# Moving VectorE's choice, residual update and v copy in a two-expert macaron block

### What is the reference?

```python
x = x + 0.5 * ffn(layernorm(x), ...)
x = x + attn(layernorm(x), ...)        # attn(y) = causal_attention(layernorm(y)) @ wo + y
x = x + 0.5 * ffn(layernorm(x), ...)

def ffn(h):                            # sequence of 16, batch 256, width 128
    q, k, v = split(ln1(h) @ qkv_weight.T)       # 16 heads of 8, 8 kv heads, each used twice
    h = h + causal_attention(q, k, v) @ proj_weight.T
    z = ln2(h)
    p, expert = top_k(softmax(z @ router_weight), 2)          # of 8 experts
    p = p / sum(p)
    # each expert takes up to 1280 tokens, in the order of the tokens
    return h + sum(p * gelu(z @ w1[expert]) @ w2[expert])     # hidden width 512
```

### Which lines change?

- `choose` is called at the end of steps 11, 15 and 17 of VectorE's loop, where it stood after the product of q and k; TensorE's `rank` and ScalarE's `exp_gap` and `keep_rows` go to the start of steps 12 and 16, and for the third batch behind the loop.
- `X = 0.5 * H2 + X`, one instruction of 128 x 4096 ahead of the experts, becomes eight of 128 x 512, each behind one of the first eight chunks of the last two experts.
- VectorE copies v from PSUM in all three projections, where ScalarE did.
- In the attention projection each set of part buffers has a semaphore which its stores raise themselves. SP no longer waits for the stores to land before it raises one and issues loads, except once, ahead of the first load.

```diff
                     if i < S:
                         qk_product(i)
-                    due(CHOOSE, i, lambda k: choose(choice_chain, k))
-                    due(PLACE, i, lambda k: find_places(choice_chain, k))
+                    due(RANK, i, lambda k: find_places(choice_chain, k))
...
                     if 0 <= i - 2 < S:
                         normalise(i - 2)
+                    due(CHOOSE, i, lambda k: choose(choice_chain, k))
...
                 for i in range(S + 2):                       # TensorE
+                    due(RANK, i, rank)
                     if i < S:
                         reduce_heads(i)
...
-                    if i >= S:
-                        due(CHOOSE, i, rank)
...
                         to_columns(i)
-                        due(CHOOSE, i, rank)
...
                 project(S - 2)
+                rank(BATCHES - 3)
                 route(BATCHES - 2)
...
                 for i in range(S + 2):                       # ScalarE
+                    due(RANK, i, exp_gap)
+                    due(RANK, i, keep_rows)
...
-                    due(CHOOSE, i, exp_gap)
-                    due(CHOOSE, i, keep_rows)
...
                 copy_projected(S - 2)
+                exp_gap(BATCHES - 3)
+                keep_rows(BATCHES - 3)
...
-                dve.scalar_tensor_tensor(X[:, :, :], H2[:, :, :], 0.5, X[:, :, :], ALU.mult, ALU.add)
                 scale(0, 0)
...
                     keep(NPAIR - 1, q)
+                    if q < 8:
+                        a, b = q * NT // 8, (q + 1) * NT // 8
+                        dve.scalar_tensor_tensor(X[:, a:b, :], H2[:, a:b, :], 0.5, X[:, a:b, :], ALU.mult, ALU.add)\
+                           .then_inc(x_halved, 1)
...
                                 sp.dma_start(...,
-                                             parts[w][u][:, :, b * B:(b + 1) * B]).then_inc(s_, 16)
-                        if wait:
-                            sp.wait_ge(q_out, n * 32 + 32)
-                            sp.wait_ge(k_out, n * 32 + 32)
-                            sp.sem_inc(parts_out, 1)
+                                             parts[w][u][:, :, b * B:(b + 1) * B]).then_inc(parts_out[u], 16)
...
                     for n in range(1, G - 1):
                         send(n // 2, n % 2)
-                        at, third = At(0, (n - 1) // 3), (n - 1) % 3
-                        load(sp, at, (third,))
-                    send(G // 2 - 1, 1, wait=False)
+                        if n == 1:
+                            sp.wait_ge(parts_out[0], CREDIT + 64)
+                        load(sp, At(0, (n - 1) // 3), ((n - 1) % 3,))
+                    send(G // 2 - 1, 1)
+                    for u in range(2):
+                        sp.wait_ge(parts_out[u], CREDIT + 64 * G // 2)
...
                         ins.then_inc(rest_ready, 1)           # VectorE; alike behind keep_k in the feed-forward halves
+                        dve.wait_ge(v_ps, done(n))
+                        dve.tensor_copy(V[:, bass.ds(n * 4, 4), :], pv[u][:, :].rearrange("p (k f) -> p k f", k=4))\
+                           .then_inc(v_copied, 1)
...
                     def high_parts(n, u):
                         act.wait_ge(qk_ps, done(n))
-                        act.wait_ge(parts_out, done(n - 2))
+                        act.wait_ge(parts_out[u], done(32 * (n - u) - 1))
...
-                        act.wait_ge(v_ps, done(n))
-                        act.activation(V[:, bass.ds(n * 4, 4), :],
-                                       pv[u][:, :].rearrange("p (k f) -> p k f", k=4), ACT.Copy)\
-                           .then_inc(v_copied, 1)
```

More of the change, by code:

```diff
@@ L453, in ffn_half @@
             pz2, plog = st_ps[1][:, 0, :], st_ps[1][:, 1, :]
-            NORM, CHOOSE, PLACE = (10, 14, 16), (11, 15, 17), (12, 16)
+            NORM, CHOOSE, RANK = (10, 14, 16), (11, 15, 17), (12, 16)
             assert all(n == b // HALVES + 4 for n, (_, b) in zip(NORM, BATCH)) and BATCHES == len(NORM) + 2
@@ L804, in ffn_half @@
             ye_out = [sm(f"ye_out{u}") for u in range(2)]
-            counted, gate_own = sm("counted"), sm("gate_own")
+            counted, gate_own, x_halved = sm("counted"), sm("gate_own"), sm("x_halved")
             xeT_ps, xeT_ready, h_ps, h_ready, y2_ps, y2_copied, ye_free, at_ready = credited = [sm(n) for n in (
@@ L983, in collect_vector @@
                 chain = Chain(dve, own2)
+                dve.wait_ge(x_halved, 8)
                 if not last:
@@ L1157, in attention_half @@
             z_ready, zT_ps, zT_ready, qk_ps, hi_ready, rest_ready, mid_ready, lo_ready, v_ps, v_copied, \
-                parts_out = credited = [sm(n) for n in (
+                parts_out0, parts_out1 = credited = [sm(n) for n in (
                     "z_ready", "zT_ps", "zT_ready", "qk_ps", "hi_ready", "rest_ready", "mid_ready", "lo_ready",
-                    "v_ps", "v_copied", "parts_out")]
-            coef, q_out, k_out, counted_groups = sm("coef"), sm("q_out"), sm("k_out"), sm("counted_groups")
+                    "v_ps", "v_copied", "parts_out0", "parts_out1")]
+            parts_out = [parts_out0, parts_out1]
+            coef, counted_groups = sm("coef"), sm("counted_groups")
             ln_own = sm("ln_own")
@@ L1169, in _, with send @@
                         sp.sem_inc(c, CREDIT)
-                    def send(i, u, wait=True):
+                    def send(i, u):
                         n = i * 2 + u
                         sp.wait_ge(lo_ready, done(n))
-                        for w, (dst, s_) in enumerate(((q_parts, q_out), (k_parts, k_out))):
+                        for w, dst in enumerate((q_parts, k_parts)):
                             for b in range(2):
-                                sp.dma_start(dst[bass.ds(i * 4 + (2 * u + b), 1), :, :, :]
-                                             .rearrange("a c f t -> f (a c) t"),
-                                             parts[w][u][:, :, b * B:(b + 1) * B]).then_inc(s_, 16)
-                        if wait:
-                            sp.wait_ge(q_out, n * 32 + 32)
-                            sp.wait_ge(k_out, n * 32 + 32)
-                            sp.sem_inc(parts_out, 1)
+                                sp.dma_start(dst[bass.ds(n * 2 + b, 1), :, :, :].rearrange("a c f t -> f (a c) t"),
+                                             parts[w][u][:, :, b * B:(b + 1) * B]).then_inc(parts_out[u], 16)
                     send(0, 0)
@@ L1280, in high_parts @@
                         ins.then_inc(hi_ready, 1)
[L1281 to L1284, removed]
                         act.wait_ge(rest_ready, done(n))
@@ L1356, in sequence @@
                             send_maxima(at.next())
-                    sp.wait_ge(q_out, G * 32)
-                    sp.wait_ge(k_out, G * 32)
                     send_maxima(At(0, 0))
```

### What did one profiled run look like?

How to read it: one execution, slowest core, us unless ns; L and a number is a source line. 1 busy time by engine, 2 the same in 40 slices (tenths; PEclk the granted TensorE clock), 3 DMA queues, 4 the chain that set the end, 5 groups by cost and what they waited for, 6 DMA issues and landing times. The chain is left out here.

```text
span 1166.6 us, 22773 instructions
## 1 busy us (share of the span) xinstructions
PE 874.2 (75%) x6923; PEld 680.9 (58%) x6923; DVE 787.4 (67%) x2385; ACT 420.4 (36%) x796; POOL 462.5 (40%) x500
## 2 busy tenths in 40 slices
PE   2876778429999904679999999687676852999991
PEld 1544556419999902346666666354354641999991
DVE  5489799525555576668888888448969952555554
ACT  1834232212222202525555555483423221222220
POOL 1000287644555581424333333200018765455551
PEclk9978778759999966959999999797877775999996
DMA  8997011012332241531111111000001101233226
GB/s 145 175 239 189 9 33 58 27 40 84 88 86 64 70 144 28 166 106 58 57 56 56 56 56 31 2 0 1 1 8 33 54 17 44 79 87 81 66 70 216
DMA packets 116882, 83.96 MB, mean 72 GB/s; under 512 B 18286, under 2 KB 106070, under 8 KB 115280
## 3 DMA queue, kind: packets, MB, share of 16 engines
q1 hardware_dynamic: 98400, 66.08, 22.4%
q0 software_dynamic: 9216, 12.40, 3.4%
q10 hardware_dynamic: 9200, 4.66, 1.5%
HBM read 42.74 MB, written 46.73 MB: 77 GB/s over the span
## 5 line engine op out<-in xcount | busy, mean ns | idle before, releaser
L701 POOL DMA_INDIRECT queue<-Z,put_at x128 | 174.7, 1365 | 311.8 <-DVE put_at L492 275.8
L964 POOL DMA_INDIRECT answers<-prodQ,answer_at x160 | 156.4, 978 | 171.5 <-DVE prodQ L940 126.0
L899 ACT ACTIVATE prodQ<-pair 128x1024 f32<-128x1024 f32 x80 | 81.9, 1024 | 261.4 <-PE pair L861 261.4
L861 PE MATMUL pair<-prodQ 128*128 128x256 f32 x640 | 159.0, 393 | 2.8 <-ACT prodQ L899 1.5
L871 PE MATMUL bank<-prodQ 128*128 128x128 f32 x1280 | 155.7, 275 | 0.0
L1147 DVE TENSOR_REDUCE kT<-bank 128x3 f32<-128x384 f32 x256 | 134.9, 553 | 30.2 <-PE bank L1139 23.8
L871 PEld LDWEIGHTS bank<-prodQ 128*128 128x128 f32 x1280 | 149.3, 192 | 0.1
L1385 POOL TENSOR_SCALAR_AFFINE_SELECT prodV<-prodV 128x512 f32<-128x512 f32 x128 | 81.5, 637 | 140.9 <-ACT prodV L1510 140.7
L908 DVE TENSOR_SCALAR prodQ<-bank,lnp 128x256 f32<-128x256 f32 x80 | 43.5, 544 | 138.3 <-PE bank L850 138.3
L861 PEld LDWEIGHTS pair<-prodQ 128*128 128x128 f32 x640 | 119.9, 198 | 18.2 <-ACT prodQ L899 2.3
L1510 ACT ACTIVATE prodV<-pair 128x768 f32<-128x768 f32 x128 | 103.4, 810 | 56.6 <-PE pair L1412 56.4
(11 more groups left out here) (198 smaller groups left out, 1739.1 us busy)
## 6 DMA issues: line engine op xcount, KB each, us to landing
queue<-blank SPq DMA_DIRECT2D x2, 5280.0 KB, 36.2
prodQ<-queue SPq DMA_DIRECT2D x80, 132.0 KB, 2.5
answers<-blank SPq DMA_DIRECT2D x2, 4096.0 KB, 29.6
prodQ<-in_L_ffn_moe_w_dram SPq DMA_DIRECT2D x32, 256.0 KB, 3.0
prodQ<-q_parts SPq DMA_DIRECT2D x33, 128.0 KB
V<-answers SPq DMA_DIRECT2D x16, 256.0 KB, 6.9
kT<-answers ACTq DMA_DIRECT2D x16, 256.0 KB, 7.9
q_parts<-kT SPq DMA_DIRECT2D x16, 192.0 KB, 2.5
```

The source lines that it names most:

```text
L701: pool.indirect_dma_start(queue, bass.IndirectOffsetOnAxis(ap=put_at[:, j, k:k + 1], axis=0), Z2[:, j, :], None, bounds_check=E * CAP - 1, ...
L861: ins = pe.matmul(st_ps[b][:, :, :].rearrange("p a c -> p (a c)")[:, f * CH:(f + 1) * CH], w1s[u][:, f * P:(f + 1) * P], xeT[b], start=Tru ...
L899: act.activation(hidden[q % 2].rearrange("p a b -> p (a b)"), st_ps[q % 2][:, :, :].rearrange("p a c -> p (a c)"), ACT.Gelu).then_inc(h_re ...
L964: pool.indirect_dma_start(answers, bass.IndirectOffsetOnAxis(ap=answer_at[q % NCH][:, a:a + 1], axis=0), ye[q % 2][:, a * D:(a + 1) * D], ...
```

### How fast was the old version?

| what | value |
|---|---|
| median time | 1169.25 us |
| the profiled execution: its own time / its span | 1168.34 / 1166.6 us |
| mean granted TensorE clock | 0.859 |
| busy: PE / DVE / ACT / POOL | 75% / 67% / 36% / 40% |
| routing loop of the second half, 803 to 940 us: DVE / PE busy | 122.66 / 96.05 us of 137 |
| end of routing, 940 to 985 us: POOL / PE / DVE busy | 29.79 / 13.23 / 17.46 us of 45 |
| experts of the second half, 985 to 1138 us: PE / DVE busy | 151.47 / 83.53 us of 153 |
| first work of TensorE in the experts, second half | 985.12 us |
| attention projection, 449 to 499 us: DVE / PE / ACT busy | 34.93 / 31.69 / 26.07 us of 50 |

### What happened to the run time?

Change in run time: -0.84%.

The changed kernel took 1154.37 us (median of seven runs, 1152.84 to 1159.24), the kernel before in the same series 1164.84 us (1160.37 to 1169.34). The ratio is 0.9916, with a 95% interval of 0.9893 to 0.9939: 9.8 us less, between 7.1 and 12.5. The profiled execution of the changed kernel spans 1157.5 us beside 1166.6 us.

What follows compares the result with a forecast made beforehand. VectorE was taken to pace the routing loop, TensorE to bound the last experts, and scatters to delay the experts' first load. Gains 7.9 + 4.8 + 2 + 1 = 15.7 us off 1169.25 gave 1153.5 us, range 1147 to 1161.

Steps and rivals of the forecast that it cites:

- X update off the scatters' path: Before the experts: scatter held by VectorE's 4.42 us update drops from 4.93 to 0.98 us; 7.9 us less in all.
- Choice at the end of its step: Routing loop: work fills VectorE's first wait for logits, the second closes; 2.4 us less per half, 4.8 us in all.
- Attention projection: Copying v eats the earlier counting's gain in middle groups; the last two groups come 2 us earlier in all.
- Feed-forward projections: TensorE runs back to back there, 3.05 us a group; the v copy brings about 0.5 us in each, 1 us.
- The way to the other side: V copy adds 0.6 us per attention-projection group, delayed ranking holds TensorE 6 us per half: 1174 us; slower had chance 0.02.

### Why was the prediction right or wrong?

**The main cause of the outcome is that VectorE's update of X no longer holds up GpSimd's scatters.** The kernel got 9.8 us faster (ratio 0.9916, 0.9893 to 0.9939). Before, a scatter that takes 0.98 us alone took 4.93 us beside the 4.42 us update, in both halves, and the experts wait for the last scatter. With a sum over rows of 4.41 us in the update's place, which reads one operand and writes little, the scatters took 0.98 us each; so did two beside a memset of 3.47 us, which reads none and writes as much as the update. With the update moved alone, the kernel ran at 0.9921 of the time before (0.9890 to 0.9952), and from the last places in the queues to the last scatter it took 10.69 us in the second half where it had taken 14.64.

**The time of 1153.5 us came out (1154.37 us), the gain did not.** I took 15.7 us off the 1169.25 us of three runs. The series that goes with the result has 1164.84 us for the kernel before, 4.4 us below. So the forecast time was near by luck, as two errors cancel: a gain put 5.9 us too large, and a starting point 4.4 us too high.

- *X update off the scatters' path, 3.95 us in each half, 7.9 us:* right, 3.96 and 3.94 us. The pieces in the last experts took 0.68 us each and not 0.55. No scatter of answers there took more than 0.99 us, and the experts took 152.9 and 153.1 us with the pieces alone added, 152.6 to 152.9 without them.
- *Choice at the end of its step, 2.4 us in each half, 4.8 us:* wrong; this is the step that failed. With the choice alone moved the ratio was 1.0004 (0.9982 to 1.0026). VectorE waited 8.71 us for the logits ahead of the first choice, in step 11, and 1.40 us ahead of the second, in step 15. I counted 1 us from the first wait; it was 0.64 us, since VectorE stood 8.09 us for the second sum over positions, which TensorE does behind the logits. I had named that sum, and the size was near. I counted 1.4 us from the second wait and wrote that the ranking hides beside the next product of 3.9 us. That holds for step 12 only: step 16 has no product of q and k. VectorE waited 2.2 us there for the ranking, and the stretch from the product of step 15 to the third batch's places became 2.2 and 1.7 us longer. The diff tells it: the product is made only for the first sixteen steps. In sum 2.6 us lost where 4.8 were forecast.
- *That VectorE needs the sum first was known and not followed up.* With TensorE's sum put ahead of the logits, and the places worked out behind a product, the same move of the choice gave 14.3 us (ratio 0.9877, 0.9835 to 0.9919), and step 11 fell from 20.55 to 13.76 us in the second half. Steps 11 and 12 of both halves account for 10.0 us of the gain. So the idea of the choice was worth more than I forecast, and the change as made kept TensorE's order that withheld it.
- *Attention projection, 2 us:* the mechanism was right, the size not: 0.3 us. Counting the stores by their transfers gave 3.6 us alone in that stage (46.46 for 50.08 us). The copy of v on VectorE cost 0.6 to 1.1 us in it alone (51.20 us, for 50.08 to 50.61 us in five kernels that leave the stage alone), but 3.3 us on top of the counting (49.80 for 46.46 us), as VectorE sets the pace once SP doesn't: its groups take 5.7 us with the copy. I had it eat the gain of the middle groups and missed that it delays the last ones too, since those start later.
- *Feed-forward projections, 1 us:* right. In the second half the first product of the loop followed the start of TensorE's last projection of v after 780.63 - 778.51 = 2.12 us, where it was 782.77 - 780.09 = 2.68 us; in the first half after 52.44 - 50.34 = 2.10 us, where it was 52.49 - 49.81 = 2.68 us. That is 1.1 us in all. With the copies alone the kernel was 3.5 us faster (0.9947 to 0.9994), more than that. A likely source is TensorE's clock behind the projection of the second half: the granted clock in the first 10 us of the loop was 0.88 with the copies alone and 0.54 before, and the first eleven steps took 56.71 us for 59.81. The first half shows no such thing, so this stays open.
- *The way to the other side, 1174 us:* its terms do not add up to its time. The copies at 0.6 us in each of eight groups and 6 us of ranking in each half are 16.8 us; with the X gain of 7.9 us taken off they give 1178 us. Neither came in that size: the copies cost 0.6 to 1.1 us in that projection, and the choice with its ranking 2.2 and 1.7 us behind step 15.

**What is left open.** The stages that the change explains come to 7.9 - 2.6 + 0.3 + 1.1 = 6.7 us, and the interval of the whole begins at 7.1 us. The spans of the two profiled executions differ by 9.1 us. The rest of that lies mostly in stretches whose work the change leaves alone: the first eleven steps of the second half's loop 3.1 us less, the experts of the second half 2.1 us less, the middle attention 1.8 us more. For the first two another clock of TensorE goes with it. Its first matmuls of the experts in the second half (start, duration in us), kernel before:

```profile
986.44 3.78 PE L861 MATMUL pair<-prodQ 128*128 128x256 f32 x8 [0.64 <-DVE prodQ L908]
...
991.43 3.78 PE L861 MATMUL pair<-prodQ 128*128 128x256 f32 x8 [0.77 <-ACT prodQ L899]
```

and with the X update alone moved:

```profile
974.14 3.78 PE L861 MATMUL pair<-prodQ 128*128 128x256 f32 x8 [0.64 <-DVE prodQ L908]
...
979.02 1.99 PE L861 MATMUL pair<-prodQ 128*128 128x256 f32 x8 [0.78 <-DVE prodQ L908]
```

The second chunk ran at 1.2 GHz in one and at 2.4 GHz in the other, and the experts took 155.0 and 153.1 us. With the choice alone or the copies alone, where nothing of the experts was changed, they took 152.6 to 152.9 us. So this difference of some 2 us in each half belongs to no edit; the profile of the kernel before had the long form in both halves, and that of the changed kernel in one. Likewise, with v copied by ScalarE in both kernels, the first half took, from the first product of q and k to that of step 11, 59.72 us before and 56.56 us with only the choice moved, which changes nothing ahead of the end of step 11. The middle attention, 1.8 us longer after the change, was 225.5 to 225.9 us in the kernel before and in all kernels with one part alone, and why it was 227.4 us with all is not explained.

### What carries over to other kernels?

Ask of every long VectorE instruction with two operands in SBUF what GpSimd is doing beside it: if a scatter that something waits for is under way, put the instruction where GpSimd is idle or not waited for. When a piece of work is moved past a wait, follow the other engine's order as well: the next instruction may wait for work that the other engine does behind the same thing. And before relying on an instruction to hide a latency, check that it exists in the step in which it is needed; of two edits in one stage, ask whether one makes the bound that the other then loads.

### What did the runs show of the hardware?

An indirect scatter of GpSimd, 0.98 us by itself, stands still while VectorE runs a large elementwise instruction on two operands in SBUF, to the end of that instruction and about 0.85 us more: the update of X ended at 965.77 + 4.42 = 970.19 us, the scatter at 966.11 + 4.93 = 971.04 us. The products of q and k and those with v do it as well: in the eight traces, of 229 routing scatters that began during such an instruction, early enough to be held up, 217 ended 0.85 us behind its end, to within 0.03 us, and the other 12 up to 0.16 us later. Timeline of GpSimd in the kernel before:

```profile
899.96 4.54 POOL L701 DMA_INDIRECT queue<-Z,put_at  x1 [0.30 <-issue]
...
908.64 2.00 POOL L701 DMA_INDIRECT queue<-Z,put_at  x1 [0.31 <-issue]
...
916.60 0.97 POOL L701 DMA_INDIRECT queue<-Z,put_at  x1 [2.57 <-DVE put_at L492]
```

The first began 0.74 us behind the start of the product of step 15 (899.22 us, 4.42 us long); the second 0.74 us behind that of a product with v (907.90 us, 1.89 us long); the third began just ahead of a product with v (916.61 us, 2.05 us long) and was not held up. Nor was that product: the next of its shape, which began near the end of a scatter, took 2.02 us. A sum over rows with one large operand, 4.41 us, held up no scatter, and a memset with a large result and no operand, 3.47 us, held up none. What is left is the second operand, or an operand together with a large result.

VectorE's work may be slowed beside GpSimd's as well. In the attention projection of the kernel before, VectorE's four updates of X for one group, ahead of GpSimd's part in the stage and beside it:

```profile
454.36 1.11 DVE L1212 TENSOR_SCALAR X<-X,tiny  x4
...
475.46 2.80 DVE L1212 TENSOR_SCALAR X<-X,tiny  x4
475.88 2.30 POOL L1237 TENSOR_TENSOR kT<-prodV,kT 128x512 bf16<-128x512 f32 x2 [2.68 <-ACT kT L1287]
```

They took 1.11 us in each of the three groups ahead of GpSimd's first instruction in the stage, and 2.80 to 2.81 us in each of the five beside its instructions. So 1.7 us of the 5.0 us which VectorE needs for a group go with GpSimd's work. It is seen in every such group, but no run moved GpSimd's part away.

The Trainium skill, "SBUF — State Buffer", section "Who interferes with whom", states that a VectorE instruction with at most one SBUF input, outside the modes that use both ports, does not contend with GpSimd; the sum over rows agrees, four scatters of 0.98 us beside its 4.41 us. The same section says that two SBUF inputs contend with a GpSimd instruction that reads SBUF, and the page's section "SBUF: two separate sides" that whichever starts first gets the shared pair of ports for the whole instruction, while the other waits. For the scatters the traces agree: 4.93 us for 0.98 beside the update, and 0.97 us for the one that began ahead of a product. For VectorE they do not: the product that began 0.01 us behind that scatter took 2.05 us, where a wait of the scatter's length would have made it 3.0. The section "Who interferes with whom" infers besides that `tensor_tensor` does not hold up the making of descriptors by GpSimd; for the indirect scatters here, which read their offsets from SBUF, the measurement differs (4.54 us beside a `tensor_tensor` of 4.42 us), and the measurement decides.

The granted clock of TensorE rose at different points of the same work in different executions. The eight large matmuls of the experts' first chunk in the second half, behind 16 to 20 us in which TensorE idled, took 3.78, 3.78, 3.58 and 3.64 us in the kernels before, with the X update alone, the choice alone and the copies alone: all or nearly all at 1.2 GHz. Those of the second chunk took 3.78 us in the first of these and 1.99 us, at 2.4 GHz, in the other three. That is worth some 2 us in each half here, and ten runs of one kernel spread over 6 to 9 us.
